# State-space stage: a DVE/PE column split of 704/320, side products in halves, and a prologue on VectorE

**Profiler page.** The page is one execution under the profiler, slowest core; times in us unless marked ns, Lnnn a source line. Parts: engine busy times, 40 slices in busy tenths (PEclk is TensorE's granted clock), DMA queues, the critical chain, the costliest instruction groups (busy, mean ns, idle before and its releaser), DMA issues. The chain is left out here.

```text
span 6482.2 us, 173452 instructions
## 1 busy us (share of the span) xinstructions
PE 5026.5 (78%) x60580; PEld 2983.8 (46%) x60580; DVE 4987.2 (77%) x10255; ACT 3330.0 (51%) x4888; POOL 3321.4 (51%) x3031
## 2 busy tenths in 40 slices
PE   4889888988889875886868966999856648777890
PEld 1333333333333333564655534666645436666440
DVE  2999999999999984897965355777679928888334
ACT  3666666666666643555741202444446517777440
POOL 6544444545444413665634573555523329888443
PEclk8999999999999997998979977999978859999995
DMA  1111111111111112221123631000011012222443
GB/s 39 46 48 46 50 42 50 42 50 43 50 47 44 48 47 78 56 57 34 42 67 101 142 107 34 17 17 17 12 36 31 26 52 73 72 75 71 128 131 104
DMA packets 620485, 368.02 MB, mean 57 GB/s; under 512 B 67337, under 2 KB 601292, under 8 KB 619852
## 3 DMA queue, kind: packets, MB, share of 16 engines
q1 hardware_dynamic: 600524, 335.54, 18.6%
q0 software_dynamic: 11648, 21.26, 1.7%
q10 hardware_dynamic: 7680, 3.15, 0.2%
HBM read 204.83 MB, written 66.85 MB: 42 GB/s over the span
## 5 line engine op out<-in xcount | busy, mean ns | idle before, releaser
L1381 ACT ACTIVATE mb_dA<-ps,mb_a_neg 128x1024 f32<-128x1024 f32 x1008 | 1123.1, 1114 | 852.1 <-PE ps L1149 693.7
L1746 DVE TENSOR_TENSOR mb_m<-mb_dA,ps 128x512 f32<-128x512 f32 x2016 | 1015.6, 543 | 0.0
L1755 DVE TENSOR_TENSOR ps<-mb_m,ps 128x512 f32<-128x512 f32 x1984 | 1008.8, 552 | 0.0
L1132 PE MATMUL ps<-mb_m,mb_ident 128*32 128x256 f32 x7936 | 637.3, 393 | 2.9 <-DVE mb_m L1739 1.7
L1181 PE MATMUL ps<-mb_m,mb_cz 128*32 128x256 f32 x8064 | 624.3, 381 | 17.2 <-DVE mb_m L1746 6.5
L1164 PE MATMUL ps<-mb_ur,mb_bl 64*128 64x256 bf16 x4032 | 391.6, 273 | 160.3 <-DVE mb_m L1746 155.3
L1739 DVE TENSOR_TENSOR mb_m<-mb_dA,ps 128x256 f32<-128x256 f32 x1008 | 413.9, 411 | 72.0 <-PE ps L1132 45.0
L1149 PE MATMUL ps<-mb_ur,mb_sel 64*128 64x256 bf16 x4032 | 397.7, 276 | 28.6 <-DMA mb_ur<-mb_pc 15.6
L1181 PEld LDWEIGHTS ps<-mb_m,mb_cz 128*32 128x32 f32 x8064 | 256.1, 110 | 206.9 <-issue 34.7
L677 POOL TENSOR_TENSOR x_p<-x_p,x_rec 128x2048 f32<-128x2048 f32 x64 | 231.7, 3620 | 211.4 <-DVE x_rec L838 211.4
L1149 PEld LDWEIGHTS ps<-mb_ur,mb_sel 64*128 64x128 bf16 x4032 | 115.1, 94 | 485.0 <-ACT mb_dA L1381 288.1
(11 more groups left out here) (493 smaller groups left out, 13198.9 us busy)
## 6 DMA issues: line engine op xcount, KB each, us to landing
mb_ur<-mb_pc SPq DMA_DIRECT2D x768, 64.0 KB
mb_bl<-mb_pc SPq DMA_DIRECT2D x576, 64.0 KB
ef_w<-in_ef_w SPq DMA_DIRECT2D x35, 514.5 KB
mx_w<-in_mx_w SPq DMA_DIRECT2D x39, 384.0 KB
moe_made<-mx_y SPq DMA_DIRECT2D x39, 256.0 KB, 2.4
ea_wqk<-in_ea_wqk SPq DMA_DIRECT2D x70, 129.0 KB
ea_wvo<-in_ea_wvo SPq DMA_DIRECT2D x70, 128.5 KB, 2.1
ea_x<-hidden SPq DMA_DIRECT2D x280, 32.0 KB, 2.0
```

Source lines behind the costliest of these rows:

```text
L1132: mm = nc.tensor.matmul(out[c:c + 32], weights[:, c:c + 32], moving, start=start, stop=stop, skip_group_check=not grouped)
L1381: nc.scalar.activation(dA[:, t % RING].rearrange("p (g n) -> p g n", g=2), ps[:, DT:DT + 2, :], ACT.Exp, scale=a_neg[:, 0:1]).then_inc(dA_ ...
L1746: nc.vector.tensor_tensor(m[:, t % RING, cols], dA[:, t % RING, cols], state(u, t - 1, cols), ALU.mult).then_inc(md_ready.sem, 1)
L1755: nc.vector.tensor_tensor(h, m[:, t % RING, cols], h, ALU.add).then_inc(hd_ready.sem, 1)
```

**Timings so far.**

- median of 3 runs: 6,489.89 us (6,489.69 to 6,494.92)
- the profiled execution's own time, its span: 6,484.01 us, 6,482.2 us
- busy over the span: PE 5026.5 us (78%), DVE 4987.2 (77%), ACT 3330.0 (51%), POOL 3321.4 (51%)
- first step of the scan to the last: 118.3 us to 2,395.3 us: 2,277 us for 1,008 steps, 2.259 us each
- one undisturbed step late in the scan (DVE L1739 at 2,386.48, 2,388.67, 2,390.86): 2.19 us
- in the scan, 285 to 425 us: of 140 us: PE 125.35 busy, DVE 137.25, ACT 89.02, POOL 66.82; granted clock 1.00
- in the scan, 705 to 845 us: PE 122.49, DVE 130.95; granted clock 0.96

**Task.**

```python
xp = rmsnorm(x, input_norm_w) @ in_proj_W
x_z, z = xp[..., :E], xp[..., E:]                       # E = 256
xc = silu(conv_depthwise(x_z, conv_W) + conv_b)         # 4 taps along the tokens
dt = clip(softplus(xc @ dt_W + dt_b), 1e-3, 0.1)
Bp, Cp = xc @ B_W, xc @ C_W                             # N = 64 states
A = -exp(A_log)
def step(h, ins):                                       # scanned over the 64 tokens
    x_t, dt_t, B_t, C_t = ins
    h = exp(dt_t[..., None] * A) * h + dt_t[..., None] * B_t[:, None, :] * x_t[..., None]
    return h, einsum('ben,bn->be', h, C_t)
y = y * silu(z);  x = x + y @ out_proj_W                # then a gated MLP
```

**Patch.** The part of the step that TensorE adds grows from 256 to 320 columns, and VectorE's 768 columns in pieces of 512 and 256 become 704 in two of 352. The side products of 512 columns are made in halves of 256, one in each of twice as many steps; they, and what ScalarE and GpSimd do for them, get new places in the chunk, step size being made in two halves of 512 columns. In the prologue VectorE makes chunk 0's gating (one fused operation), step size and splits, and both first gatings of x; two of three large memsets go to VectorE; the norm no longer waits for the weights. Semaphores of all stages are raised by five engines in turn. Three later stages issue their weight loads from ScalarE's queue.

```diff
     def semaphore(self, name):
         sem = self.nc.alloc_semaphore(name=f"{self.name}_{name}")
+        self.engines[len(self.handles) % 5].sem_inc(sem, 1)
         self.handles.append(sem)
-        self.nc.gpsimd.sem_inc(sem, 1)
...
-        PE_PART = slice(768, 1024)
-        DVE_PARTS = [slice(0, 512), slice(512, 768)]
+        PE_PART = slice(704, 1024)
+        DVE_PARTS = [slice(0, 352), slice(352, 704)]
...
@@ tensor: side products @@
-                def conv(i, f, k):
...
-                    mm = by_quarters(ps[:, PJ, :], w_conv[:, k, 128 * f:128 * f + 128], xT[:, :, k:k + 64], k == 0, k == 3)
+                def conv_tap(i, f, n):
+                    half, k = n // 4, n % 4
...
+                    cols, rows = slice(256 * half, 256 * half + 256), slice(4 * half, 4 * half + 4)
+                    mm = by_quarters(ps[:, PJ, cols], w_conv[:, k, 128 * f:128 * f + 128], xT[:, rows, k:k + 64],
+                                     k == 0, k == 3)
...
@@ tensor: first() @@
                         turn(i)
...
                         for f in range(2):
...
+                            for n in range(8):
+                                conv_tap(i, f, n)
...
+                        if i == 0:
+                            for e in range(2):
+                                for n in range(4):
+                                    project_dt(0, 0, e, n)
+                            pe.wait_ge(dtp_taken.sem, dtp_taken.at(0))
                         for j in range(4):
                             gates(i, j)
...
                     products((0, 1), (0, 0), 0)
                     products((0, 2), (0, 1), 0)
+                    pe.wait_ge(bc_taken.sem, bc_taken.at(1))
+                    for e in range(2):
+                        for n in range(4):
+                            project_dt(1, 1, e, n)
...
@@ tensor: in a chunk, quarter j, step tl of 16 @@
-                        if j == 2 and lead2:
...
-                            elif tl in (10, 11, 12, 13):
-                                conv(i + 2, 0, tl - 10)
-                        if j == 3 and lead2:
...
-                            if tl in (7, 8, 9, 10):
-                                conv(i + 2, 1, tl - 7)
-                            elif tl in (11, 12, 14, 15):
-                                gates(i + 2, {11: 0, 12: 1, 14: 2, 15: 3}[tl])
...
+                        if lead >= 2 and tl >= 8:
+                            conv_tap(i + 2, 0, tl - 8)
+                    elif lead >= 2 and tl >= 8:
+                        if j == 2:
+                            conv_tap(i + 2, 1, tl - 8)
+                        else:
+                            project_dt(i + 2, u, (tl - 8) // 4, (tl - 8) % 4)
...
@@ gpsimd: first() @@
-                    pool.wait_ge(w_loaded.sem, w_loaded.at(0))
...
-                    for n in range(1, LP_STEPS + 1):
-                        step_size(0, 0, n)
                     for j in range(2):
-                        own_rows(0, j)
                         direct(0, j)
-                        split_rest(0, j)
-                        split_lo(0, j)
...
@@ vector: first() @@
+                    nc.vector.memset(bl[:], 0.0).then_inc(zeroed.sem, 1)
+                    nc.vector.memset(cz[:], 0.0).then_inc(zeroed.sem, 1)
...
+                    gate_x(0)
+                    first_steps()
+                    own_rows(0)
+                    split_rest(0)
+                    split_lo(0)
                     weigh_bc(0, 0)
+                    own_rows(1)
+                    split_rest(1)
+                    split_lo(1)
                     weigh_bc(0, 1)
-
+                    gate_x(1)
...
@@ moe_experts, moe_join, gqa @@
-                for dst, src in loads:
-                    sp.dma_start(dst, src).then_inc(w_loaded.sem, 16)
...
             @block.scalar
             def _(act):
+                for dst, src in loads:
+                    act.dma_start(dst, src).then_inc(w_loaded.sem, 16)
```

More of the change, by code:

```diff
@@ L63, in __init__ @@
         self.nc, self.mem, self.name, self.handles = nc, mem, name, []
+        self.engines = [nc.gpsimd, nc.sync, nc.scalar, nc.vector, nc.tensor]
         mem.callback(self.end)
@@ L1106, in chunk @@
                         store(i - 1, 3)
+                    if lead >= 3:
+                        load_x(i + 3)
                     load_res(i, 1)
@@ L1283, in first, with side @@
                     products((0, 2), (0, 1), 0)
-                def chunk(i, u, lead, lead2, trail):
+                    pe.wait_ge(bc_taken.sem, bc_taken.at(1))
+                    for e in range(2):
+                        for n in range(4):
+                            project_dt(1, 1, e, n)
+                def side(i, u, j, tl, lead, trail):
+                    k = 4 * i + j
+                    ahead = j < 2 or lead
+                    behind = j > 0 or trail
+                    if tl == 1 and ahead:
+                        if j == 0 and lead:
+                            pe.wait_ge(dtp_taken.sem, dtp_taken.at(i + 1))
+                        elif j == 1 and lead:
+                            pe.wait_ge(cn_ready.sem, cn_ready.at(i + 1))
+                        elif j >= 2 and lead >= 2:
+                            pe.wait_ge(conv_taken.sem, conv_taken.at(i + 2, j - 1))
+                        else:
+                            pe.wait_ge(y_ready.sem, y_ready.at(k - 2))
+                        if j < 2:
+                            turn_u(i, j + 2)
+                        else:
+                            turn_u(i + 1, j - 2)
+                    if tl == 2 and ahead:
+                        if j < 2:
+                            project_bc(i, u, j + 2)
+                        else:
+                            project_bc(i + 1, 1 - u, j - 2)
+                    if tl == 4 and behind:
+                        if ahead:
+                            pe.wait_ge(bc_taken.sem, bc_taken.at(k + 2))
+                        else:
+                            pe.wait_ge(y_ready.sem, y_ready.at(k - 2))
+                        if j == 0:
+                            turn_y(i - 1, 1 - u, 3)
+                        else:
+                            turn_y(i, u, j - 1)
+                    if tl == 6 and behind:
+                        if j == 0:
+                            project_out(i - 1, 3)
+                        else:
+                            project_out(i, j - 1)
+                    if tl == 8:
+                        if behind:
+                            pe.wait_ge(y_ready.sem, y_ready.at(k - 1))
+                        else:
+                            pe.wait_ge(bc_taken.sem, bc_taken.at(k + 2))
+                    if j == 0:
+                        if lead >= 2:
+                            if tl == 8:
+                                turn(i + 2)
+                            elif tl == 10:
+                                pe.wait_ge(xT_ready.sem, xT_ready.at(i + 2))
+                            if tl in (10, 11, 12, 13):
+                                gates(i + 2, tl - 10)
+                        if lead and tl == 14:
+                            if lead >= 2:
+                                pe.wait_ge(gates_taken.sem, gates_taken.at(i + 2))
+                            project_c(i + 1, 1 - u, 0)
+                            project_c(i + 1, 1 - u, 1)
+                        if lead and tl == 15:
+                            project_c(i + 1, 1 - u, 2)
+                    elif j == 1:
+                        if lead and tl == 0:
+                            project_c(i + 1, 1 - u, 3)
+                        if lead >= 2 and tl >= 8:
+                            conv_tap(i + 2, 0, tl - 8)
+                    elif lead >= 2 and tl >= 8:
+                        if j == 2:
+                            conv_tap(i + 2, 1, tl - 8)
+                        else:
+                            project_dt(i + 2, u, (tl - 8) // 4, (tl - 8) % 4)
@@ L1286, in chunk @@
+                def chunk(i, u, lead, trail):
                     for t in range(T):
-                        j, tl = t // 16, t % 16
-                        k = 4 * i + j
                         if 1 <= t < T - 1:
@@ L1294, in chunk @@
                             contract(i - 1, T - 1)
[L1296 to L1341, removed]
-                            if tl in (7, 8):
-                                project_dt(i + 1, 1 - u, 0, tl - 7)
-                            elif tl in (9, 10):
-                                project_dt(i + 1, 1 - u, 1, tl - 9)
-                            elif tl in (12, 13):
-                                project_c(i + 1, 1 - u, tl - 12)
@@ L1478, in first @@
                 def first():
+                    for j in range(4):
+                        norm(0, j)
                     act.wait_ge(w_loaded.sem, w_loaded.at(0))
@@ L1483, in first @@
                     act.wait_ge(set_pool.sem, set_pool.at(0))
-                    act.wait_ge(set_dve.sem, set_dve.at(0))
```

(51 more changed lines are left out.)

331 lines of the change are left out of this document (182 added, 149 removed).

**Estimate beforehand.** The prediction took VectorE to bound the scan, 2,277 us or 35% of the time. Its terms summed as 6,489.9 - 67 - 22 - 32 - 26 - 4 = 6,339 us, range 6,290 to 6,390 us.

**Outcome.** The edit saved 1.4% of the run time.

| | before | after |
|---|---|---|
| median | 6,490.6 us (4 runs) | 6,402.99 us (4 runs, 6,400.06 to 6,406.75) |
| ratio | | 0.9864, 95% interval 0.9847 to 0.9881 |
| span of the profiled execution | 6,482.2 us | 6,405.1 us |
| first step of the scan | 118.3 us | 80.0 us |
| first step to last (1,007 intervals) | 2,274.8 us | 2,243.7 us |

The kernel is 87.6 us faster. Forecast were 6,339 us, 151 us faster; the time lies above the range of 6,290 to 6,390 us. The direction was right and the gain came out at 58% of its forecast size.

What follows compares the result with a forecast made beforehand.

Steps and rivals of the forecast that it cites:

- The shorter VectorE step (67 us): Scan: VectorE's columns per step go from 1,792 to 1,728 at 1.04 ns each, 67 ns a step, 67 us in all.
- Waits for TensorE fall by 22 us: Scan: VectorE waits 43.6 us for TensorE's addition; making side products in halves should give back about 22 us.
- The rival of the forecast: Scan: TensorE's longer addition or lowered clock makes steps of 2.35 us, costing 92 us, ending at 6,520 us; slower: 0.04.
- The remark that a part of the 67 us would more likely be lost: Scan: rather than TensorE fully becoming the limit, part of the shorter VectorE step's 67 us is lost; no size given.
- Prologue (32 us): Before the first scan step: faster step size on VectorE, earlier norm and splits, less TensorE's queue order; 32 us saved.
- Stage starts (26 us): All stages: some 400 semaphores, about 0.09 us each on GpSimd; with five engines four fifths go, 26 us.
- Weight loads from ScalarE's queue (4 us): Three later stages: issuing weight loads from ScalarE's queue saves 4 us.

**Why the prediction was right in direction and wrong in size.**

The forecast was a sum of five terms, 151 us; 88 us came. The kernel got faster because the first step of the scan comes 38.3 us sooner, the scan from first to last step is 31.1 us shorter, and the other stage starts are 22.5 us shorter in sum. The gain was smaller than forecast because of one term: VectorE's waits for TensorE's addition were to fall by 22 us and rose by 35, as ScalarE's late copies kept holding TensorE up and the new split took away the reserve that had hidden much of the lateness.

**The shorter VectorE step (67 us): right.** 1.04 ns per column times 64 columns gave 67 ns; the undisturbed step went from 2.189 to 2.123 us. The two pieces of 352 columns took 518 ns each where the line through 256 and 512 gives 510, but the step as a whole followed it.

**Waits for TensorE fall by 22 us: wrong, the step that failed.** VectorE's waits rose from 45.0 to 80.4 us, and the scan's time beyond undisturbed steps (its excess) from 70.5 to 105.9 us, so that 31 us of scan were gained instead of 89. This one term makes 58 of the 63 us missing. The forecast put the waits of the kernel before down to long side products and a lowered clock, and gave back half of them for making the side products in halves; the new split it left out of the term.

- The cause was misread. With nothing changed in the kernel before but ScalarE's copies put ahead of its decay, VectorE's waits fell from 45.0 to 16.1 us: 29 of the 45 us were late copies, which halves don't remove. With the split back at 256 columns and the rest of the change kept, the waits stayed at 45.1 us and the scan gained only 4.5 us; waits that the halves ended came again before steps 19 and 20, where the new places put a projection right ahead of the step that needs its copy.
- The waits depend on TensorE's reserve, the time between the end of its addition and VectorE's need for it, and the split takes from it: 67 ns by the shorter step, 0.11 us by the longer addition and 0.07 us by its later start, together 1.08 us down to 0.84. With the split alone, on the kernel before, the step fell by 67 ns and the excess rose by 61 us: 6,489.8 us, ratio 0.9991, nothing gained.

Once the reserve is short, the halves and their places bring 25.7 us (2,269.4 to 2,243.7 us) where they brought 4.5, and with them the split brings 26.6 us where it brought 5.4. Each is worth little without the other as long as the copies are late, so two terms added up could not be right.

**What made TensorE late: shown.** ScalarE's copies of TensorE's results stood behind the 1.11 us decay of the same step, and TensorE's in-order queue waited for them. With the copies put ahead of the decay, no work changed, the changed kernel fell from 6,403.0 to 6,352.1 us and the excess from 105.9 to 48.7 us; the waits at the turns of the quarters (51 us) vanished. It isn't the whole cause: at 320 columns, with copies ahead of the decay but whole side products in their old places, the excess is still 76.1 us. The scan with the copies ahead is 88 us shorter than before, nearly the 89 us forecast, but by a reordering that was in no term: luck, not confirmation.

**The rival of the forecast (TensorE becomes the limit, or its clock is lowered more often): in part.** It named the right engine. It counted 0.16 us more per step, where the addition grew by 0.11 us (0.63 to 0.74), and it added up busy time, which counts the overlapping ends of matmuls. TensorE was not at its limit: with the copies ahead of the decay the same work at 320 columns, and then 352, ran faster, though in steps with a half product it needs 2.08 of VectorE's 2.12 us (at 352 columns 2.13 of 2.09). The clock was no cause of the rise: over the whole scan the granted clock was 0.99 before and 1.00 after, from 705 to 845 us 0.96 and 0.98, and in both kernels it was 1.00 (2.4 GHz) in most stretches of the scan:

```profile
705.00:845.00 140.00, 129.04 (x1852) 55.75 (x1848) 129.76 (x310) 87.56 (x113) 60.88 (x62) 0.98 0.19 47
845.00:985.00 140.00, 132.36 (x1925) 57.30 (x1920) 135.43 (x324) 90.66 (x117) 65.52 (x66) 1.00 0.18 47
```

(Time in the stretch; busy PE, PEld, DVE, ACT, POOL; granted clock; DMA share; GB/s.) The remark that a part of the 67 us would more likely be lost was right, but it had no place in the sum.

**Prologue (32 us): the number nearly right, the working only in part.** The first step moved from 118.3 to 80.0 us, 38.3 us, of which 2.8 are the start's semaphores: 35.5 us. Two terms came as forecast: the norm's first product is transposed at 13.5 instead of 29.4 us, 13 us sooner beside the semaphores, and VectorE makes the step size and its product with x in 12.6 us (31.95 to 44.50) where GpSimd took 28.9. Another 14 us, between the transposes and the step size, no term names: VectorE's gating, and the step-size projection put ahead of the gates. Against that, 8 us more than before pass between the moment when u (step size times x) is ready and the first step (35.5 us, before 27.2). The forecast named that limit: u was ready at 44.5 us and turned at 55.7, behind chunk 1 in TensorE's queue. It is not the only one. From there the pieces' 21 DMAs, one issue every 0.63 us, hold TensorE idle for 13 us. Turning u first brought the start forward by only 1.2 us, because the first decay then stood behind the added projection in TensorE's queue and behind copies in ScalarE's.

**Stage starts (26 us): the number right, by two errors that nearly cancel.** Barrier to barrier the 14 starts fell from 46.9 to 21.6 us in sum, 25.3 us (the first of them, 2.8 us, is counted in the prologue's 38.3); alone on the kernel before, the edit brought 23.4 us. But GpSimd raised 524 semaphores, 0.08 us each, not some 400 at 0.09; and less than four fifths of that went, since the five engines are not equally fast: in the changed kernel's trace one takes 0.06 us on SyncE, 0.07 on ScalarE, 0.08 on GpSimd, 0.09 on VectorE and 0.15 on TensorE, which now ends last. No run leaves TensorE out of the turn.

**Weight loads from ScalarE's queue (4 us): not there.** The forecast gave no working for them. With the loads back on SyncE's queue the changed kernel took 6,403.5 us against 6,403.0. In grouped-query attention the weights were already first in the queue before; that moving them therefore only lets the inputs come beside them is argued, not shown.

The range was too narrow on the side where the coupling of split and halves lay, which no term counted.

**What to carry to other kernels.**

When work moves from the engine that sets the pace to the one behind it, count the receiver's reserve per step, which shrinks by the shorter pace, the longer work and its later start; price it together with whatever else lightens the receiver, not as separate terms. In a pipeline over in-order queues, let an engine do the short copies on which the other engine's queue waits before its own long operation that is needed two steps later: here that was worth 51 us of 6,403, more than the split and the halves gained in the scan. Before waits are put down to the length of the other engine's work, look in the timeline at what that engine itself waits for. Semaphores raised one after the other by one engine ahead of a barrier cost time in every stage.

**What the runs showed of the hardware that I had not expected.**

GpSimd's `tensor_scalar` depends much on its form. In the kernel before, adding a constant to 1,024 columns (one operation, no second) took 2,769 ns; in the changed one the same addition, written as times 1.0 plus the constant on 512 columns, took 618 ns, 1,236 for 1,024. The width is not what does it: a multiplication and an addition in one operation on 1,024 columns took 1,045 ns already in the kernel before. Nor is it the second operation as such, for a maximum and a minimum on 1,024 columns took 3,637 ns there.

```profile
L1621 POOL TENSOR_SCALAR mb_lp<-mb_lp 128x1024 f32<-128x1024 f32 x42 | 116.3, 2769 | 6.7 <-POOL mb_lp L1609 5.5
```

```profile
L1658 POOL TENSOR_SCALAR mb_lp<-mb_lp 128x512 f32<-128x512 f32 x78 | 48.2, 618 | 11.4 <-POOL mb_lp L1645 10.2
```

GpSimd wasn't on the path in the scan, so the time did not show it. In the prologue, whose step size VectorE now makes, a 512-column operation of that kind took 0.43 us.
